# The end of attention and the choice of experts: three banks for the last heads, layer norm by pairs, gate logits in rows

### What is the reference?

```python
def attention(x, ctx, wq, wk, wv, wo, ...):          # 16 heads of 128, 4 key heads
    ...
    out = einsum('bhlm,bmhd->blhd', softmax(scores), v_full)
    return out.reshape(B, L, 16 * 128) @ wo

def top2(x, gate_w, gate_b, w1, b1, w2, b2):         # 8 experts, 2 for each token
    gate_probs = softmax(x @ gate_w + gate_b)
    weights, selected = top_k(gate_probs, 2)
    weights = weights / sum(weights)
    comb = scatter(weights, selected)                # tokens x experts
    h = gelu(einsum('nd,edf->enf', x, w1) + b1)
    return einsum('ne,end->nd', comb, einsum('enf,efd->end', h, w2) + b2)

x = x + attention(layernorm(x), ctx, ...)
x = x + top2(layernorm(x), ...)
```

### What was edited?

The output products of the last group's heads go to banks 4, 5, 7 and 4, the first two of them earlier. While attention drains, tiles 0 to 3 are transposed by pairs into one bank each, copied as they are (no high and low part), and their logits are made in rows, as plain fp32 products with the tokens as weights and 8 columns; a third pair is normalised and its logits are made before the block ends. The last block makes the fourth pair, chooses by pairs, and splits two weight pieces ahead of the last bias sums.

```diff
+    def tensor_of_pair(self, pe, pair, bank):
+        for r in range(2):
+            t = 2 * pair + r
+            pe.wait_ge(self.normed, t + 1)
+            for k in range(KD):
+                at = (2 * k + r) * P
+                ins = pe.transpose(bank[:, at:at + P], self.h[:, t % HT, k * P:(k + 1) * P], self.ident[:])
+        ins.then_inc(self.turned, 1)
+
+    def scalar_of_pair(self, act, pair, bank, hT):
+        act.wait_ge(self.turned, pair + 1)
+        act.activation(hT, bank[:], ACT.Copy).then_inc(self.hi_ready, 1)
...
+        def out_bank(g, h):
+            return banks[(4, 5, 7, 4)[h]] if g == GROUPS - 1 else banks[7]
...  attention, ScalarE
-                    next_norm.scalar_hi(act, 0)
+                    for pair in range(2):
+                        next_norm.scalar_of_pair(act, pair, banks[pair], qs[:, pair])
...
             heads(step)
+            next_norm.scalar_of_pair(act, 2, banks[2], ks[:, 0])
...  attention, TensorE
-                at_least(pe, s["out_added"], (g * REP + h) * 2)
+                if g < GROUPS - 1 or h == 2:
+                    at_least(pe, s["out_added"], (min(g * REP + h, GROUPS * REP - REP)) * 2)
+                elif h == 3:
+                    pe.wait_ge(s["out_added"], (g * REP + 1) * 2)
...
                 if is_step(g, n, 9):
-                    next_norm.tensor(pe, 0)
+                    pe.wait_ge(s["highest_done"], GROUPS * UNITS)
+                    for pair in range(2):
+                        next_norm.tensor_of_pair(pe, pair, banks[pair])
+                if is_step(g, n, 11):
+                    pe.wait_ge(next_start.small_loaded, 64)
+                    for pair in range(2):
+                        next_start.logits_of_pair(pe, next_norm, pair, banks[pair], qs[:, pair])
...
-                if n == 3 and lies(g - 1):
+                if n == (1 if g == GROUPS else 3) and lies(g - 1):
                     project_out(g - 1, before, 0)
-                if n == 5 and lies(g - 1):
+                if n == (2 if g == GROUPS else 5) and lies(g - 1):
                     project_out(g - 1, before, 1)
...
             heads(step)
+            pe.wait_ge(s["pT_lo"], GROUPS * UNITS)
+            next_norm.tensor_of_pair(pe, 2, banks[2])
+            next_start.logits_of_pair(pe, next_norm, 2, banks[2], ks[:, 0])
...  attention, VectorE
-                if is_step(g, n, 10):
-                    next_norm.vector_lo(v, 0)
+                if is_step(g, n, 14):
+                    v.wait_ge(next_start.h_stored[0], 16)
+                    next_norm.vector_normalize_pair(v, 0)
...
-                if n in (3, 5, 7) and lies(g - 1):
-                    add_out(g - 1, b - 1, (n - 3) // 2)
+                if n in ((1, 2, 7) if g == GROUPS else (3, 5, 7)) and lies(g - 1):
+                    add_out(g - 1, b - 1, {1: 0, 2: 1, 3: 0, 5: 1, 7: 2}[n])
...  start of the last layer
-        split(p, self.gw[0][:], self.gw[1][:], self.gate[:, 0:KD * ED], s["gw_hi"], s["gw_lo"])
+    def logits_of_pair(self, pe, norm, pair, bank, hT):
+        pe.wait_ge(norm.hi_ready, pair + 1)
+        for r in range(2):
+            for k in range(KD):
+                at = (2 * k + r) * P
+                ins = pe.matmul(bank[:, r * ED:(r + 1) * ED], hT[:, at:at + P],
+                                self.gate[:, k * ED:(k + 1) * ED], start=r == 0 and k == 0,
+                                stop=r == 1 and k == KD - 1, skip_group_check=True)
+        ins.then_inc(self.logits_done, 1)
...  last layer, ScalarE
-            copy_logitsT(0)
-            norm.scalar_hi(act, 1)
-            copy_logitsT(1)
-            act.wait_ge(s["gap_ready"], 2)
+            norm.scalar_of_pair(act, 3, banks[3], hT_last[:])
+            act.wait_ge(s["gap_ready"], 4)
...  last layer, TensorE
-            pe.wait_ge(s["gw_lo"], 1)
-            logits_of(0)
-            turn_logits(0)
-            norm.tensor(pe, 1)
-            logits_of(1)
-            turn_logits(1)
+            norm.tensor_of_pair(pe, 3, banks[3])
+            start.logits_of_pair(pe, norm, 3, banks[3], hT_last[:])
...  last layer, VectorE; choose() now takes a pair of tiles instead of four
             norm.vector_moments_of_pair(v, 1)
             v.wait_ge(start.small_loaded, 64)
-            v.wait_ge(start.h_stored[0], 16)
-            norm.vector_normalize_pair(v, 0)
+            choose(0)
             norm.vector_normalize_pair(v, 1)
-            norm.vector_lo(v, 1)
-            choose(0)
-            choose(1)
+            for pair in range(1, 4):
+                choose(pair)
...
             row_weights()
+            w_lo(2)
+            w_lo(3)
             for i in range(1, 4):
                 add_b2(i)
-            w_lo(2)
-            w_lo(3)
             turn_lo(0)
```

More of the change, by code:

```diff
@@ L145, in vector_normalize_pair @@
         v.wait_ge(self.rstd_ready, 2 + pair)
-        v.wait_ge(self.turned, KD)
+        v.wait_ge(self.turned, pair + 1)
         for t in range(a, b):
@@ L1158, in project_out @@
                     pe.wait_ge(s["wo_lo"], kv + 1)
-                at_least(pe, s["out_added"], (g * REP + h) * 2)
+                if g < GROUPS - 1 or h == 2:
+                    at_least(pe, s["out_added"], (min(g * REP + h, GROUPS * REP - REP)) * 2)
+                elif h == 3:
+                    pe.wait_ge(s["out_added"], (g * REP + 1) * 2)
                 for j in range(2):
-                    ins = product(pe, banks[7][:, j * D:j * D + D], both(OT, ALL, h, slice(j * P, j * P + P)),
+                    ins = product(pe, out_bank(g, h)[:, j * D:j * D + D], both(OT, ALL, h, slice(j * P, j * P + P)),
                                   both(wo, ALL, slice(h * D, h * D + D)))
@@ L1308, in add_out @@
                     t, n = 2 * (b % B) + j, 2 * h + j
-                    v.scalar_tensor_tensor(x[:, t, :], banks[7][:, j * D:j * D + D], rtotal[:, g % 2, n:n + 1],
+                    v.scalar_tensor_tensor(x[:, t, :], out_bank(g, h)[:, j * D:j * D + D], rtotal[:, g % 2, n:n + 1],
                                            x[:, t, :], ALU.mult, ALU.add).then_inc(s["out_added"], 1)
@@ L1409, in __init__ @@
         self.constants_ready = sem("d_constants_ready")
[L1410 to L1413, removed]
+        self.logits_done = sem("d_logits_done")
         self.loads = [(self.gate[:], dram["gate"], self.small_loaded),
@@ L1430, in split @@
     def split(self, p):
-        s = self.ready
         p.memset(self.ones16[:], 1.0).then_inc(self.constants_ready, 1)
@@ L1462, in top2_ffn @@
         ALL = slice(None)
-        gate, gw, table = start.gate, start.gw, start.table
+        gate, table = start.gate, start.table
         raw = sb("d_w_raw", [P, RING, PIECE], F32)
@@ L1473, in top2_ffn @@
         logitsT = sb("gate_logitsT", [ED, 2, HALF], F32)
+        hT_last = sb("hT_of_last_pair", [P, HALF], F32)
         logits = sb("logits", [P, TILES, ED], F32)
@@ L1508, in top2_ffn @@
         slot_expert = sb("d_slot_expert", [P, SLOTS - ED], I32)
-        names = """route_matmuls logitsT_copied gap_ready second_ready hit_ready
+        names = """route_matmuls gap_ready second_ready hit_ready
             counts_copied combine_ready combineT_copied placed gather_ready scatter_ready weight_ready
@@ L1514, in top2_ffn @@
         s = {n: sem("d_" + n) for n in names.split()}
-        s.update(start.ready)
         raw_loaded = [sem(f"d_raw_loaded{i}") for i in range(RING)]
         gathered = [sem(f"d_gathered{i}") for i in range(AHEAD)]
-        routed = {n: i + 1 for i, n in enumerate("""logitsT_half0 logits_half0 logitsT_half1 logits_half1 counts
+        routed = {n: i + 1 for i, n in enumerate("""counts
             ranks combineT b2_of_tiles0 row_tokens row_weights b2_of_tiles2 b2_of_tiles4 b2_of_tiles6""".split())}
@@ L1623, in turn_hi @@
                                ACT.Copy).then_inc(s["hs_hi"], 1)
-            def copy_logitsT(half):
-                act.wait_ge(s["route_matmuls"], routed[f"logitsT_half{half}"])
-                act.activation(logitsT[:, half], banks[4 + half][0:ED, :], ACT.Copy).then_inc(s["logitsT_copied"], 1)
-            copy_logitsT(0)
-            norm.scalar_hi(act, 1)
-            copy_logitsT(1)
-            act.wait_ge(s["gap_ready"], 2)
+            norm.scalar_of_pair(act, 3, banks[3], hT_last[:])
+            act.wait_ge(s["gap_ready"], 4)
             act.activation(second[:], gap[:], ACT.Exp).then_inc(s["second_ready"], 1)
@@ L1692, in down @@
                 ins.then_inc(s["down_done"], 1)
[L1694 to L1703, removed]
             def sum_b2(i):
@@ L1711, in sum_b2 @@
                 ins.then_inc(s["route_matmuls"], 1)
-            pe.wait_ge(s["gw_lo"], 1)
-            logits_of(0)
-            turn_logits(0)
-            norm.tensor(pe, 1)
-            logits_of(1)
-            turn_logits(1)
+            norm.tensor_of_pair(pe, 3, banks[3])
+            start.logits_of_pair(pe, norm, 3, banks[3], hT_last[:])
             pe.wait_ge(start.constants_ready, 3)
```

(17 more changed lines are left out.)

### Where does the old version spend its time?

How to read it: one execution, slowest core, us unless ns; L and a number is a source line. 1 busy time by engine, 2 the same in 40 slices (tenths; PEclk the granted TensorE clock), 3 DMA queues, 4 the chain that set the end, 5 groups by cost and what they waited for, 6 DMA issues and landing times. The chain is left out here.

```text
span 865.0 us, 15585 instructions
## 1 busy us (share of the span) xinstructions
PE 793.8 (92%) x5055; PEld 707.0 (82%) x5055; DVE 719.6 (83%) x1584; ACT 456.9 (53%) x949; POOL 351.7 (41%) x404
## 2 busy tenths in 40 slices
PE   4898999999777999999999999998967899999995
PEld 3675888888666888998899879988845899999995
DVE  5776698888888999999999999999967688888882
ACT  2112422222125766667666666666513578777772
POOL 2201122212335655666555565564101354444433
PEclk9998999999978999999999999999975799999998
DMA  6001011111010010000100100000034778798822
GB/s 241 1 0 37 20 37 55 41 49 36 1 49 1 26 49 2 1 7 24 46 2 1 43 2 1 1 1 1 2 117 166 239 213 226 204 252 217 225 46 25
DMA packets 24247, 58.55 MB, mean 68 GB/s; under 512 B 5161, under 2 KB 11569, under 8 KB 23665
## 3 DMA queue, kind: packets, MB, share of 16 engines
q1 hardware_dynamic: 18128, 48.75, 16.9%
q0 software_dynamic: 5760, 7.87, 5.7%
q10 hardware_dynamic: 288, 1.05, 0.4%
HBM read 51.63 MB, written 6.03 MB: 67 GB/s over the span
## 5 line engine op out<-in xcount | busy, mean ns | idle before, releaser
L1030 ACT ACTIVATE PT_hi<-bank 128x384 fp32r<-128x384 f32 (+1 forms) x128 | 69.9, 546 | 96.2 <-PE bank L1133 96.2
L1285 DVE CUSTOM_DVE_ANT_0 minus_scores<-bank,above,r 128x384 f32<-128x384 f32 (+1 forms) x128 | 86.7, 678 | 7.0 <-POOL r L950 5.7
L1022 ACT ACTIVATE probs<-minus_scores,minus_highest 128x384 f32<-128x384 f32 (+1 forms) x128 | 85.5, 668 | 8.8 <-DVE minus_highest L1285 8.8
L1570 POOL DMA_INDIRECT out_x<-d_y_rows,d_scatter_index x30 | 50.8, 1693 | 91.5 <-DVE d_y_rows L1787 86.9
L1294 DVE TENSOR_TENSOR PT_lo<-bank,PT_hi 128x384 fp32r<-128x384 f32 (+1 forms) x128 | 79.0, 618 | 6.0 <-ACT PT_hi L1030 5.9
L1768 DVE TENSOR_TENSOR d_w_lo<-d_w_raw,d_w_hi 128x1024 fp32r<-128x1024 f32 x60 | 73.4, 1226 | 7.6 <-ACT d_w_hi L1599 6.9
L941 POOL TENSOR_TENSOR squares<-q_rows 128x512 f32<-128x512 f32 x32 | 33.8, 1057 | 99.6 <-ACT kv_rows L992 98.1
L88 PE MATMUL bank<-d_hT_of_slot_hi,d_w_lo 128*128 128x256 f32 x240 | 69.8, 291 | 2.4 <-DVE d_hT_of_slot_lo L1778 2.4
L1133 PE MATMUL bank<-ident,probs 128*128 128x128 f32 x448 | 69.8, 272 | 2.0 <-DVE PT_lo L1294 2.0
L89 PE MATMUL bank<-d_hT_of_slot_lo,d_w_hi 128*128 128x256 f32 x240 | 68.7, 286 | 0.0
L90 PE MATMUL bank<-d_hT_of_slot_hi,d_w_hi 128*128 128x256 f32 x240 | 68.5, 286 | 0.0
(11 more groups left out here) (265 smaller groups left out, 2737.3 us busy)
## 6 DMA issues: line engine op xcount, KB each, us to landing
d_w_raw<-in_wd SPq DMA_DIRECT2D x60, 512.0 KB, 4.7
b_w_raw<-in_wb SPq DMA_DIRECT2D x17, 384.0 KB, 3.0
c_w_raw<-in_wqkv SPq DMA_DIRECT2D x4, 1024.0 KB, 4.8
c_wo_raw<-in_wo SPq DMA_DIRECT2D x4, 512.0 KB, 3.5
ctxT_raw<-in_ctxT ACTq DMA_DIRECT2D x2, 512.0 KB, 7.0
x<-in_x SPq DMA_DIRECT2D x2, 512.0 KB, 7.1
h_rows<-h SPq DMA_DIRECT2D x2, 512.0 KB, 5.4
out_x<-x SPq DMA_DIRECT2D x1, 1024.0 KB, 8.4
```

Of the source, the lines that this page charges most:

```text
L1022: act.activation(probs[:, slot, 0:keys], minus_scores[:, slot, 0:keys], ACT.Exp, bias=minus_highest[:, slot:slot + 1], scale=-1.0, accum_o ...
L1030: act.activation(PT[0][:, n // 4, 0:kt, n // 2 % 2, j * P:j * P + P], banks[2 + j][:, 0:kt * P].rearrange("p (k n) -> p k n", k=kt), ACT.C ...
L1285: v.tensor_tensor_reduce(minus_scores[:, slot, 0:keys], banks[slot][:, 0:keys], weights.above[:, KEYS - keys:], r[:, b % 4, n % 2, n // 2: ...
L1570: p.indirect_dma_start(out=out, in_=y[:, i % 2, t, :], in_offset=None, compute_op=ALU.add, out_offset=bass.IndirectOffsetOnAxis(ap=scatter ...
```

### How fast was the old version?

| | us |
|---|---|
| median of 3 runs | 866.73 (863.71 to 868.48) |
| profiled execution, its own time | 866.76 |
| its span in the profile | 865.0 |
| TensorE busy | 793.8 (92%) |
| VectorE busy | 719.6 (83%) |
| ScalarE busy | 456.9 (53%) |
| GpSimd busy | 351.7 (41%) |

### What did the forecast say?

Between attention's end and the first expert product no engine is full: one chain crosses the engines, then TensorE is the chain. Savings of 5.7 (choice), 0.9 (splits) and 0.6 us (tail) sum to 7.2: 859.5 us, likely 855.5 to 864.

### Faster or slower?

New time over old: 0.9929, so faster.

The changed kernel took 861.43 us (859.62 to 862.06, 9 runs) against 867.58 us (863.71 to 868.5, 9 runs) before: a ratio of 0.9929, 95% interval 0.9920 to 0.9939. That is 6.15 us less, 0.71%; 7.2 us were forecast. The profiled execution itself took 860.75 us.

A forecast was written before the change was run, and what follows sets the result against it.

The forecast's parts named there:

- The new road of the choice: Last block, statistics of the last pair to last choice: 7.5 us, ending near 648.4 against 654.08, 5.7 us saved.
- What the stretch gives reaches the end: From the first expert product TensorE is the chain to the end, so savings before it arrive nearly whole.
- The order of the splits: Before the first expert product: splitting two weight pieces ahead of the bias sums removes 2.27 us there, counted as 0.9.
- Attention's tail: Before the common start: lost waits, less twelve native products and a third pair of transposes on TensorE, save 0.6 us.
- The clock taken as unchanged: Changed stretch, attention's end to first expert product: clock unchanged from the 0.50 of the kernel before.
- The way to no gain: Native products cost 0.46 us each: common start 4 us later, choice 1, later clock rise 3; 868 us, no own chance.

### Why was the prediction right, and where a term was wrong?

The main cause of the 6.15 us is a shorter road to the choice of experts. From the common start of the last block, where VectorE makes the statistics of the last pair of tiles, to the last choice the kernel before took 13.21 us, the changed one 7.74. Of these 5.47 us, 5.00 lie ahead of the last logits, which VectorE could use 6.38 us behind the common start instead of 11.38. The last transposes start 1.41 us earlier, because they no longer stand behind the logits of the first four tiles on TensorE, and the way from them to the logits is 3.59 us shorter: two tiles instead of four, no low part to be made, four native products instead of six long ones, no copy and turn of transposed logits. The choice behind the last logits gives only 0.47 us (1.36 instead of 1.83), because the kernel before also chose half of its tiles early. That early choice must be kept: with all choices held until the last logits were there, the stretch grew to 11.64 us and the kernel took 865.66 us. The single steps of the shorter road were read from the traces and not undone one by one.

**The new road of the choice, 5.7 us forecast: right.** It measured 5.47. The forecast put the new road at 7.5 us; its terms as printed add up to 7.09, and it measured 7.74. One assumption in it failed without harm: the choices of the second and third pair were to cover transposes, copy and products of the last pair, but VectorE waited 0.91 us more, because the last pair's native products took 1.88 us at the lower clock. The choice of one pair was sized at 1.4 and took 1.27.

**What the stretch gives reaches the end: right.** From the first expert product to the end of the span it took 188.28 us before and 188.29 after.

**The order of the splits, 0.9 us forecast: right.** It measured 0.89; with the two splits put back alone the stretch behind the choice grew by 0.99 us. Of their 2.27 us not more came back because the bias sums and the gathered rows end the stretch right behind them.

**Attention's tail, 0.6 us forecast as saved: wrong in sign.** From the reciprocal of the last group's sums on VectorE, which lies ahead of the moved heads and the native products, to the common start of the last block it took 13.27 us instead of 11.38, 1.89 more. The step that failed is that the waits lost would pay for the work added on TensorE. Two things showed in its place. The output products of two heads (1.4 us) and the first native products (1.71 us, from 631.54 to 633.25) now stand ahead of the last values product, so ScalarE copied the last half of the attention output 6.13 us behind the reciprocal instead of 2.96; with the native products alone moved behind it, the tail was 1.07 us shorter and the kernel took 859.18 us. And the common start waited for the third pair: moving its copy and products into the last block made the tail 1.47 us shorter and the kernel took 859.76 us. The three banks do what they are for: with the heads put back into one bank the tail was 1.92 us longer, some 0.8 of it by the lower clock, and the kernel took 863.01 us.

**The clock taken as unchanged: right where the chain of the choice runs, wrong in the tail.** While the last two heads were made it had fallen to the lower of its levels, 1.2 GHz: their twelve products started 0.21 us apart, against 0.12 for the same products in 629 to 631 us. The kernel before ran the third head at 0.12 and only the fourth at 0.21.

**The way to no gain did not come.** It put 0.46 us on a native product with 8 columns, which would move the common start back by 4 us and the choice by 1, and it added 3 us for a later rise of the clock. Measured were 0.23 us for a native product at the full clock (1.85 for 8) and 0.47 at the lower (1.88 for 4); of the twelve ahead of the common start the first eight took 1.85 us and the last four 1.06, so its price held only for the last pair, behind the start. The 0.46 us were those of one of the two instructions that a native product makes: the bias sums show x12 for six products. The Trainium skill, "FP8 and Floating Point Precision", section "TensorE Precision Notes", counts four passes for a true fp32 product; the trace agrees within a tenth, with 0.91 us for a bias sum of 256 columns, where four times the 0.21 us between products of 256 columns at the same clock are 0.84 us.

**What stays open.** By the stretches the change is worth 4.5 us, and the medians differ by 6.15 (interval 5.3 to 6.9). In the two profiled executions the missing 1.74 us lie ahead of the drain, in unchanged code; without them the measured gain would be well short of the 7.2 us forecast, so that the total came so near is in part luck. The clock differs there: from 27 to 30 us it was at 0.53 before and at 1.00 after, and the changed kernel was 1.65 us ahead by 34 us. But that does not settle it. Five variants of the changed kernel, alike up to the drain, had 0.50 to 0.63 from 27 to 30 us and reached the reciprocal between 627.6 and 629.3 us, two of them as early as the changed kernel. So one trace does not tell whether the changed kernel starts better as a rule or by chance. Nor is the stretch behind the first expert product fixed: it took 187.2 to 187.8 us in these variants, with the same code. Differences of about 1 us between single traces of the variants are therefore read by stretches here, not by their times. The Trainium skill, "TensorE: Matmul & The Clock Gate", section "The HAM clock gate", has the moment of the rise vary from run to run; these traces agree, with 0.50 to 1.00 in that one stretch.

### What carries over to other kernels?

Where engines hand work to each other in a chain, fewer steps and fewer tiles on the way to the last result pay most: here 5.0 of 5.5 us. Work that the chain needs from several tiles should be done for each tile as it comes, so that only the last one stands in the chain: holding all choices until the last logits cost 3.9 us. To see which of the two made a gain, split the stretch where the last input arrives, and look whether the kernel before did not already do the early part. Work taken out of one chain is to be placed where the engine waits, not ahead of the instruction that the next engine waits for, and not ahead of a common start: the same eight products cost 1.07 us more in one place than two steps later. A change of order has to be checked for what it does to the clock of TensorE, since small native products double in price with it.

### What did the runs show of the hardware that was not expected?

A native fp32 product with 128 tokens as weights and 8 columns takes as long as its weight loads: for 8 products the loads of the changed kernel were busy for 1.87 us and the matmuls for 1.85. Timeline of the weight loads:

```profile
631.43 1.87 PEld L1472 LDWEIGHTS bank<-gate_w,q_rows 128*128 128x128 f32 x16
```

With the three banks alone in the kernel before, TensorE kept its full clock longer (0.97 from 640 to 645 us, where the kernel before had 0.50), although it had stood idle for 2.69 us just ahead of the third head; the untouched choice behind it was 2.06 us shorter. In the changed kernel the clock fell behind 1.46 us of idle time at the same place (0.66 from 635 to 640 us); the third pair's native products then took 1.06 us, near the price at the full clock, and the last pair's 1.88. Such a swing is as large as most single terms of this change.
